# Output projection of a ViT tower: two units spread over the last heads' steps, two weight pieces quantised there

### What is the reference?

```python
h = h + attn(layernorm(h))     # 32 heads of 32, causal, D = 1024
h = h + ffn(layernorm(h))      # low rank, 2752 inner columns
h = h + layernorm(h) @ weight.T + bias
h = h + mx_ffn(layernorm(h))   # last layer
...
att = jax.nn.softmax(jnp.where(causal, q @ k.T / math.sqrt(hd), -jnp.inf), axis=-1)
out = (att @ v).transpose(0, 2, 1, 3).reshape(b, l, d)
return out @ Wo.T + bo
...
def mx_linear(x, w):           # groups of 32 share a power-of-two scale
    return jnp.einsum('bsh,oh->bso', mx_qdq(x), mx_qdq(w))
return mx_linear(jax.nn.silu(mx_linear(x, w_gate)) * mx_linear(x, w_up), w_down)
```

### Which lines change?

Two points "tail" are added behind the 16 attention points, one piece each, on VectorE and GpSimd. The last value point and the first point of the output projection take one piece each, where they took two. TensorE no longer computes units 0 and 1 of the output projection as wholes: blocks 0 to 4 of unit 0 come in step 16 (counted from 0), block 5 of unit 0 and blocks 0 and 1 of unit 1 in step 17, blocks 2 to 5 of unit 1 in step 18, block 6 of both in step 19, and block 7 of each where the unit stood. With the points, the pieces that a DMA transposes are numbers 9 to 24 instead of 10 to 25.

```diff
     for m in range(KD):
-        put(("v", m), 1 + m % 2)
+        put(("v", m), 1 + m % 2 if m < KD - 1 else 1)
     for g in range(GROUPS):
         put(("att", g), 1)
+    for i in range(2):
+        put(("tail", i), 1)
     for m in range(KD):
-        put(("wo", m), 1 if m else 2)
+        put(("wo", m), 1)
...
-    if point[0] == "att" or point[0] == "wl":
+    if point[0] in ("att", "tail", "wl"):
         return 0
...
             if i < GROUPS:
                 steps("att", i)
+        for i in range(2):
+            steps("tail", i)
         for m in range(KD):
             add_block(1, m)
             steps("wo", m)
...
             if g < GROUPS:
                 steps("att", g)
+            elif g < GROUPS + 2:
+                steps("tail", g - GROUPS)
...
+        def out_blocks(m, ks):
+
+            w = chunk_wait(pe, "wo", m)
+            if ks[0] == 0:
+                pe.wait_ge(*emptied(U["k", KD - 1]))
+            for k in ks:
+                pe.wait_ge(sem["o_copied"], NB * k + NB)
+                last = pe.matmul(unit_bank("wo", m)[:, 0:T], w[:, P * k:P * k + P], oT[:, k], start=k == 0, stop=k == KD - 1)
+            if ks[-1] == KD - 1:
+                last.then_inc(sem["unit_ready"], 1)
...
             if 3 <= g < GROUPS + 3:
                 weights_T(g - 3)
+            if g == GROUPS + 2:
+                out_blocks(1, (2, 3))
             if 2 <= g < GROUPS + 2:
                 scores(g - 2)
             if g < GROUPS:
                 turns("att", g)
             if 3 <= g < GROUPS + 3:
                 values(g - 3)
+            if g == GROUPS:
+                out_blocks(0, (0, 1, 2, 3, 4))
+            if g == GROUPS + 1:
+                out_blocks(0, (5,))
+                out_blocks(1, (0, 1))
+            if g == GROUPS + 2:
+                out_blocks(1, (4, 5))
+            if g == GROUPS + 3:
+                out_blocks(0, (6,))
+                out_blocks(1, (6,))
             if g >= 4:
                 heads_T(g - 4)
...
-        layer("wo", square_layer("wo", "wo", oT), 1)
+        out_unit = square_layer("wo", "wo", oT)
+        layer("wo", lambda m: out_unit(m) if m >= 2 else out_blocks(m, (KD - 1,)), 1)
```

### What does the profiler show before the change?

How to read it: one execution, slowest core, us unless ns; L and a number is a source line. 1 busy time by engine, 2 the same in 40 slices (tenths; PEclk the granted TensorE clock), 3 DMA queues, 4 the chain that set the end, 5 groups by cost and what they waited for, 6 DMA issues and landing times.

```text
span 587.1 us, 10369 instructions; the slowest of 8 cores (578.8 to 587.1 us)
## 1 busy us (share of the span) xinstructions
PE 460.7 (78%) x3054; PEld 382.5 (65%) x3054; DVE 452.3 (77%) x842; ACT 182.4 (31%) x396; POOL 259.0 (44%) x342
## 2 busy tenths in 40 slices
PE   0156658988899999968998788897799447998877
PEld 0145546877788888856876666685577326787745
DVE  4988778999788888856898689999469977277841
ACT  3744320543233333331222433342210006222210
POOL 3755701666744444423694456655625840000000
PEclk9977986997788888865997899999789875899989
DMA  6500001477997778733782286776607000000001
GB/s 174 170 0 1 4 1 36 130 228 245 246 189 199 172 185 172 192 92 99 214 235 83 89 253 226 239 233 211 205 27 222 28 1 1 2 2 1 2 18 55
DMA packets 37685, 71.62 MB, mean 122 GB/s; under 512 B 19968, under 2 KB 21248, under 8 KB 37632
## 3 DMA queue, kind: packets, MB, share of 16 engines
q1 hardware_dynamic: 37632, 70.98, 42.4%
HBM read 65.72 MB, written 1.05 MB: 114 GB/s over the span
## 4 chain that ended last, share of the span: by engine, by line
PE 34%; DVE 25%; DVEq 12%; issue 10%; DMA 8%; POOL 5%; ACT 4%; SPq 0%; ACTq 0%; POOLq 0%
PE ps L1485 17%; DVEq L769 7%; DMA quant<-wgu 4%; DVE quant L285 4%; DVE quant L281 4%; PE ps L1781 4%; PE ps L1603 3%; PE ps L1627 2%; DMA quant<-wd 2%; POOL quant L680 2%; PE ps L1614 2%; PE ps L1465 1%; DVE quant L267 1%; DMA ring<-v 1%; POOL mx_weights L542 1%
## 5 line engine op out<-in xcount | busy, mean ns | idle before, releaser
L680 POOL TENSOR_TENSOR quant<-quant 128x1024 f32<-128x1024 f32 (+1 forms) x67 | 123.8, 1847 | 9.9
L1485 PE MATMUL ps<-yT_t,ring 128*128 128x257 f32 x416 | 110.2, 428 | 2.2 <-DVE hT_t L1027 2.2
L1485 PEld LDWEIGHTS ps<-yT_t,ring 128*128 128x128 f32 x416 | 88.7, 218 | 17.7 <-issue 3.1
L285 DVE TENSOR_REDUCE quant<-quant 128x32 f32<-128x1024 f32 (+1 forms) x67 | 78.6, 1173 | 3.6 <-DMA quant<-wgu 2.6
L272 POOL TENSOR_SCALAR quant<-quant 128x32 int32<-128x32 int32 (+1 forms) x67 | 22.3, 333 | 132.3 <-DVE quant L267 131.3
L1485 PE MATMUL ps<-mx_weights,ring 128*128 128x257 f32 x256 | 67.0, 420 | 1.9 <-DVE mx_weights L990 1.0
L1485 PE MATMUL ps<-pz,ring 128*128 128x257 f32 (+1 forms) x208 | 55.4, 408 | 12.4 <-DVE pz L1089 4.5
L784 DVE TENSOR_TENSOR mx_weights<-quant,ps 128x1024 bf16<-128x1024 fp8e4 (+2 forms) x59 | 60.1, 1030 | 4.7
L281 DVE TENSOR_SCALAR quant<-quant 128x1024 fp8e4<-128x1024 f32 (+3 forms) x81 | 61.7, 762 | 2.6 <-POOL quant L680 1.3
L1485 PEld LDWEIGHTS ps<-mx_weights,ring 128*128 128x128 f32 x256 | 52.8, 212 | 11.3 <-issue 2.8
L1485 PEld LDWEIGHTS ps<-pz,ring 128*128 128x128 f32 (+1 forms) x208 | 40.7, 202 | 23.9 <-issue 17.8
(11 more groups left out here) (249 smaller groups left out, 840.4 us busy)
## 6 DMA issues: line engine op xcount, KB each, us to landing
quant<-wgu SPq DMA_DIRECT2D x43, 512.0 KB, 3.9
quant<-wd SPq DMA_DIRECT2D x16, 512.0 KB, 4.6
ring<-v SPq DMA_DIRECT2D x12, 512.0 KB, 6.6
ring<-wv SPq DMA_DIRECT2D x8, 512.0 KB, 11.3
ring<-wq SPq DMA_DIRECT2D x8, 512.0 KB, 4.5
ring<-wk SPq DMA_DIRECT2D x8, 512.0 KB, 4.3
ring<-wo SPq DMA_DIRECT2D x8, 512.0 KB, 3.9
ring<-wl SPq DMA_DIRECT2D x8, 512.0 KB, 5.2
```

The source lines that it names most:

```text
L285: return v.tensor_reduce(amax, x, AX.X, ALU.max, apply_absolute_value=True)
L680: pool.tensor_tensor(x, x, per_group(inverse), ALU.mult).then_inc(sem["q_scaled"], 1)
L1485: last = pe.matmul(unit_bank(kind, m)[0:rows_, 0:T], lhs(k), rhs(k), start=k == ks[0], stop=k == ks[-1])
```

### How fast was the old version?

| what | value |
|---|---|
| time, median of 3 runs | 588.03 us (582.01 to 588.49) |
| the profiled execution | 588.6 us, its span 587.1 us |
| TensorE matmul busy | 460.7 us (78%) |
| VectorE busy | 452.3 us (77%) |
| ScalarE busy | 182.4 us (31%) |
| GpSimd busy | 259.0 us (44%) |
| mean granted TensorE clock, slowest core | 0.861 |
| from 152 to 241 us (attention) | TensorE busy 89.00 of 89.00 us, VectorE 75.49, clock 0.80 |
| from 241 to 269 us (last heads) | TensorE 19.60 of 28.00 us, VectorE 17.47, GpSimd 7.00, clock 0.66 |
| from 269 to 309 us (output projection) | TensorE 37.66 of 40.00 us, VectorE 34.86, GpSimd 29.28, clock 0.87 |

### Faster or slower?

The edit saved 1.0% of the run time.

The changed kernel takes 581.68 us (median of 17 runs, 574.67 to 584.02) against 587.95 us of the kernel before in the same comparison (17 runs). The ratio is 0.9896, 95% interval 0.9878 to 0.9915: 6.1 us faster by this ratio, clear of noise, and within 2%. The profiled execution has a span of 580.1 us on its slowest core, core 0; that of before had 587.1 us on core 2.

The account below looks back on a forecast made before the run. TensorE bounds the attention steps, a latency chain the drain, VectorE and GpSimd the output projection. Gains of 1.7 and 4.0 us (5.0 less 1 of delay) make 5.7 off 588.0; it predicted 582.5 us, range 577 to 588.

Parts of the forecast that it names:

- hand-over: Last head to unit 0's residual: one piece of 3.8 us and 1.2 us of the slow unit go, 5.0 us gained.
- The piece in front of the masked keys: Where the attention begins: with one piece fewer, TensorE's 1.73 us wait for GpSimd's masked keys goes, 1.7 us gained.
- no change in the attention's steps: The 16 steps after the attention's start are bound by TensorE and keep their pieces, so no change was expected.
- The drain: Behind the last head step: two pieces fill VectorE's idle 3.55 and 3.77 us; the last head ends 1 us later.
- ways to a slower kernel: Drain: both pieces delay a head's output by 3.8 us each, clock at half, about 592 us; over 2% slower 0.03.
- The clock: While the heads drain: added products keep the granted clock, half before, nearer full, shortening scores and transposes; no separate size.
- the pace of the seven units: Output projection: VectorE and GpSimd set 4.51 us per unit between the residuals of units 0 and 7; that pace stays.

### Why was the prediction right, and which step failed?

The kernel gained 6.1 us where 5.7 were forecast, but the steps were not right one by one; two errors stood against each other. The main cause of the gain is the hand-over from the heads to the output projection: VectorE's first residual needs unit 0 from TensorE and the pieces ahead of it on VectorE, and the change takes away most of both. In the median over the eight cores the time from the last head's transpose to the first residual fell from 8.00 us to 2.40 us. With the products moved and the projection's first point lightened, and the attention's start left as before, the kernel took 582.19 us, ratio 0.9923 (0.9887 to 0.9958). Neither half is enough. The products alone gave 585.74 us (0.9975, interval over 1): two pieces, 7.2 us together on core 0, still stood ahead of the residual. The two pieces moved without the products gave 586.67 us (0.9977, interval over 1): VectorE then waited 5.11 us for a whole unit 0. The projection's first point lightened with nothing else moved was not run.

The times below are again medians over the eight cores, each of one profiled execution, unless a core is named. The 16 head steps are counted from 0, so step 15 is the last.

**The piece in front of the masked keys, forecast 1.7 us, and no change in the attention's steps.** The wait was there, and on the cores that set the time it went. The size was too small, as the wait cost more than itself: TensorE ran the query unit behind it in 5.48 us on the slowest core before, at a granted clock of 0.65, and in 4.39 us after, at 0.81. On the cores with the commonest clock pattern the stretch from the first scores to the values of step 12 fell from 95.35 to 93.91 us. Over the chip the values of step 12 came 3.2 us earlier (246.25 and 243.07 us), but in the other kernels, with this piece moved or not, they came between 242.3 and 244.5 us, as the granted clock ahead of them differed from core to core. With this piece alone moved the kernel took 585.36 us (0.9966, 0.992 to 1.0012). The size, an estimated 2 to 3.6 us, isn't settled closer than that. On cores with a higher clock the wait was longer, 6.10 and 6.56 us, and 2.70 and 2.36 us of it stayed with the piece moved.

**The drain (from the values of step 12 to the last head's transpose), forecast 1 us longer.** This is the step that failed: it took 4.35 us more, 25.71 us instead of 21.36. The prediction read VectorE's two idle times of 3.55 and 3.77 us as holes that the two pieces fill, and let a faster clock make up for the rest. But neither piece stands in its hole. VectorE works in program order, and each piece stands behind the maxima of one step's scores and in front of the output of an earlier step; the holes begin behind that output. On the slowest core of the kernel before, VectorE idled only 0.65 us in the place of the second piece, in front of step 14's output:

```profile
261.80 0.16 DVE L1057 TENSOR_TENSOR den_t<-ps,mx_weights 128x4 f32<-128x4 f32 x1 [0.65 <-PE ps L1627]
```

So a piece pushes an output back, and what the hole behind takes up depends on who waits for that output. The first piece cost little: alone it made the drain 22.2 us, and with the products 21.3 us. The second costs more. It begins just when step 14's values are coming and ends at 261.8 us, and the output of step 14, which the last step's values wait for, is made only then. That output is also 1.27 us slower, as GpSimd scales the piece at the same time (1.55 us instead of 0.28 for one multiplication). TensorE idles 2.19 us, and the products behind that run while the granted clock is 0.50, the 1.2 GHz level, where it was 0.81 without the idle time: 2.06 and 1.92 us instead of 1.32 and 1.23. The two losses make 3.6 us; the last values and a transpose, slower too (1.60 us instead of 1.22, 0.42 instead of 0.31), bring it to 4.1 us. On core 0 the drain was 26.2 us in the change and 22.15 us in the kernel with the attention's start as before and no second piece in the drain. With the second piece moved into the feed-forward layer and all else as in the change, the drain was 21.58 us and the way from the values of step 12 to the last residual 3.9 us shorter; the kernel took 581.77 us, as the piece cost 3.8 us in its new place. Without the products the second piece cost 2.1 us, 24.25 us of drain with both pieces and 22.18 us with the first alone: there the granted clock of core 0 was already 0.50 to 0.52 through the drain of either kernel, and no faster clock was there to lose.

The prediction had the right mechanism among its ways to a slower kernel: both pieces in front of a head's output, each with its full price. That came true of the second piece and not of the first.

**The clock.** That the added products would keep it nearer full is half right. In the kernel before it was granted at 0.50, the 1.2 GHz level, from 255 to 269 us on the slowest core; in the change it was 0.81 from 255 to 262 us and 0.60 in the mean from 262 to 270 us, with the fall behind the new idle time. The first five block products ran at 0.57 in the mean and took 4.08 us, or 0.82 us each, where a block product of a later unit took 3.70 / 8 = 0.46 us at a granted clock of 1.00. That too was not counted, and it put the transposed weights of step 14 back by 2.3 us (12.20 us behind the values of step 12 on core 0, where it was 9.93 us on the slowest core before).

**The hand-over, forecast 5.0 us less, and the pace of the seven units, forecast as before.** The hand-over took 5.60 us less. The seven units, from the first to the last residual, were 1.29 us faster (31.55 to 30.26). The prediction had this pace set by VectorE and GpSimd alone, but on the slowest core before, VectorE had waited 0.90 and 0.59 us for TensorE's units 1 and 2, and these waits went.

**The sum.** Forecast: 1.7 - 1.0 + 5.0 = 5.7 us (taken from 588.0 that is 582.3, not 582.5). By the medians of the cores: 3.2 - 4.35 + 5.60 + 1.29 = 5.7 us up to the last residual. So the range held the time because the loss in the drain, missed by 3.4 us, was met by 1.5 us more at the start, 0.6 at the hand-over and 1.3 in the seven units; that they met so closely is luck. The account isn't closed to tenths: between the slowest cores of the two profiled executions the last residual came 5.95 us earlier (308.08 and 302.13 us) and the span was 7.0 us shorter, with no change in the work behind.

### What carries over to other kernels?

Where a consumer waits for two producers, take the work from in front of both in one change: here neither half was clear of noise (0.9975 and 0.9977), and with both the time from the last transpose to the first residual fell by over 5 us. An idle time in a latency chain isn't a hole of that length for filler work. Read where the filler stands in its engine's order, in front of the output that others wait for or behind it; the first filler also moves the chain, so read where the second one will then stand, what it holds up on the other engines and what clock they have afterwards. Work that is moved out of one stage is only gained if its new place has room; a piece of about 3.8 us cost some 4 us in the drain and 3.8 us in the feed-forward layer.

### What did the runs show of the hardware?

A multiplication on VectorE with both inputs in SBUF (L1062, 128x128) took 0.28 us alone and 1.25 to 1.77 us in the change (1.17 to 1.49 us in the kernel before) when it began while GpSimd scaled a piece (1.91 us). On all cores, through the attention and the drain, it then ended 0.13 to 0.16 us behind GpSimd's instruction every time. By the Trainium skill (SBUF — State Buffer, "Who interferes with whom"), a VectorE instruction with two SBUF inputs and a GpSimd instruction that reads SBUF contend for one read interface, and the later one waits out the earlier; the trace agrees.

Behind some idle times of TensorE the traces show a lower granted clock. After 1.73 us on the slowest core before, the clock was 0.65 over the next 5.5 us, against 0.81 later in the attention, and the next unit took 5.48 us instead of 4.39. After 2.13 us in the change the next five block products ran at 0.57. After 2.19 us further on it was 0.50 from 265.5 us on. It wasn't so on every core: on core 3 of the change the products behind an idle time of 2.66 us ran at a granted 1.00 and took 1.12 and 1.03 us, where core 0 had 2.06 and 1.92. With the products alone moved, the drain was 20.6 us on three cores and 23.6 us on three others of one execution.
